# A ring of two PSUM banks for hidden products, projections and outputs, with the hidden products gated and squared in place

## The diff under test

The two banks become one ring. The 3 projections of a head, its experts' z, the 2 output chunks and the transposed gates use them alternately, in the order in which TensorE comes to them (`USERS`), and each waits until the user two places before it is done with its bank. An expert's z is gated in its bank, squared in its bank, and its low half is subtracted from there. So a bank with a z is free when that low half is written, and no longer when it is gated. The scratch tiles `e_t` and `e_sq` are gone. The upper half of v is copied to scratch instead of to `x` and `mixed`.

The orders of the three engines are new. TensorE computes the output's first chunk ahead of `norm(h, 0)`, `norm(h, 1)` ahead of the fourth expert, and the last two projections of the next head directly after each other. VectorE takes the low half of a head's last expert before the next head begins, and ScalarE takes `y_high(h, 1)` within its head. The router's weights are loaded ahead of those of v, and one more piece of weights is split ahead of the loop.

```diff
+def users(h):
+
+    f = fills(h)
+    z = [[("z", e)] if e is not None else [] for e in f]
+    outs = [[("out", KC * (h - 1) + chunk)] if h else [] for chunk in range(KC)]
+    p = [[("qk", 3 * (h + 1) + turn)] if h + 1 < HKV else [] for turn in range(REP + 1)]
+    turn = [("turn", 0)] if h == 0 else []
+    return z[0] + z[1] + turn + outs[0] + z[2] + outs[1] + z[3] + p[0] + z[4] + p[1] + p[2]
+
+
+LAST_OUT = KC * (HKV - 1)
+USERS = ([("qk", turn) for turn in range(REP + 1)] + [user for h in range(HKV) for user in users(h)]
+         + [("z", TAIL[0]), ("out", LAST_OUT), ("z", TAIL[1]), ("out", LAST_OUT + 1)])
+USER = {user: n for n, user in enumerate(USERS)}
...
-        def proj_bank(h, turn):
-
-            return z_ps if h == 0 and turn == 1 else proj_ps
+        def bank(kind, n):
+
+            return ring_ps[:, 2 + USER[kind, n] % 2]
...
+            def wait_bank(kind, n):
+
+                last = USER[kind, n] - 2
+                if last >= 0:
+                    was, of = USERS[last]
+                    pe.wait_ge({"qk": qk_ready, "z": ex0.h_split, "out": out_added, "turn": rt_copied}[was], of + 1)
+
             def project(h, turn):
                 n = TURNS[turn]
                 if turn == 0:
                     wait_w(pe, "qk", h)
                     pe.wait_ge(xn_ready, HALVES)
-                if h == 0:
-                    after(pe, qk_ready, turn - 1)
-                elif turn:
-                    pe.wait_ge(qk_ready, 3 * h + turn)
-                else:
-                    after(pe, out_added, KC * (h - 1))
-                if h == 1 and turn == 0:
-                    pe.wait_ge(rt_copied, 1)
+                wait_bank("qk", 3 * h + turn)
                 for k in range(KC):
                     at = (k * (REP + 1) + n) * DH
-                    mm = product3(pe, proj_bank(h, turn), w(w_hi, "qk", h, at), w(w_lo, "qk", h, at),
+                    mm = product3(pe, bank("qk", 3 * h + turn), w(w_hi, "qk", h, at), w(w_lo, "qk", h, at),
                                   xn_hi[:, k], xn_lo[:, k], k == 0, k == KC - 1)
...
             def output(h, chunk):
                 pe.wait_ge(wc_ready, h + 1)
-                if chunk:
-                    pe.wait_ge(out_added, KC * h + 1)
-                elif h == HKV - 1:
-                    pe.wait_ge(out_added, KC * h)
+                wait_bank("out", KC * h + chunk)
                 for q in range(REP):
                     i = h * REP + q
                     pe.wait_ge(y_ready, i + 1)
                     at = q * D + chunk * P
-                    mm = product3(pe, proj_ps, wc_hi[:, h % WC_SLOTS, at:at + P], wc_lo[:, h % WC_SLOTS, at:at + P],
+                    mm = product3(pe, bank("out", KC * h + chunk), wc_hi[:, h % WC_SLOTS, at:at + P], wc_lo[:, h % WC_SLOTS, at:at + P],
                                   y_hi[:, i % Y_SLOTS], y_lo[:, i % Y_SLOTS], q == 0, q == REP - 1)
...
             def z_first(e):
-                after(pe, ex0.gated, e)
+                wait_bank("z", e)
                 wait_w(pe, "e0", e)
                 for k in range(KC):
-                    mm = product3(pe, z_ps, w(w_hi, "e0", e, k * P), w(w_lo, "e0", e, k * P),
+                    mm = product3(pe, bank("z", e), w(w_hi, "e0", e, k * P), w(w_lo, "e0", e, k * P),
                                   xn_hi[:, k], xn_lo[:, k], k == 0, k == KC - 1)
...
+            decay_sums()
             values(1, [0])
-            decay_sums()
-            values(1, [1])
             turn_g()
             for h in range(HKV):
                 f, last = fills(h), h == HKV - 1
                 scores(h, 0)
                 scores(h, 1)
                 if h == 0:
-                    values(1, [2])
+                    values(1, [1])
                 fill(f[0])
                 scores(h, 2)
                 scores(h, 3)
                 if h == 0:
-                    values(1, [3])
+                    values(1, [2])
                 fill(f[1])
                 if h == 0:
-                    pe.wait_ge(qk_ready, REP + 1)
-                    turn_gates(0, weight0, proj_ps)
+                    values(1, [3])
+                    wait_bank("turn", 0)
+                    turn_gates(0, weight0, bank("turn", 0))
                 scores(h, 4)
+                if h:
+                    output(h - 1, 0)
                 norm(h, 0)
                 weigh(h, 0)
                 scores(h, 5)
-                if h:
-                    output(h - 1, 0)
-                fill_z(f[2])
+                fill(f[2])
                 if h:
                     output(h - 1, 1)
-                fill_out(f[2])
+                norm(h, 1)
+                fill_z(f[3])
+                weigh(h, 1)
+                fill_out(f[3])
                 if not last:
                     project(h + 1, 0)
-                fill(f[3])
-                norm(h, 1)
-                weigh(h, 1)
+                fill(f[4])
                 if not last:
                     project(h + 1, 1)
-                fill(f[4])
-                if not last:
                     project(h + 1, 2)
-            for e in TAIL[:-1]:
-                fill(e)
+            fill(TAIL[0])
             output(HKV - 1, 0)
-            fill(TAIL[-1])
+            fill(TAIL[1])
             output(HKV - 1, 1)
...
             def square_first(e):
                 if e is not None:
                     act.wait_ge(ex0.gated, e + 1)
                     after(act, ex0.used, e - H_SLOTS + 1)
-                    act.activation(h_hi[:, e % H_SLOTS], e_t[:, e % 2], ACT.Square)
-                    after(act, ex0.h_split, e - 1)
-                    act.activation(e_sq[:, e % 2], e_t[:, e % 2], ACT.Square).then_inc(ex0.h_ready, 1)
+                    act.activation(h_hi[:, e % H_SLOTS], bank("z", e), ACT.Square)
+                    act.activation(bank("z", e), bank("z", e), ACT.Square).then_inc(ex0.h_ready, 1)
...
                 square(h, 4)
                 log_norm(h, 0)
                 invert(h, 0)
                 square(h, 5)
                 y_high(h, 0)
+                split_ahead(step + 2)
+                square_first(f[2])
+                split_wc(h)
                 if not last:
                     decays(h + 1)
-                split_wc(h)
-                split_ahead(step + 2)
-                square_first(f[2])
                 split_ahead(step + 3)
+                log_norm(h, 1)
+                invert(h, 1)
+                square_first(f[3])
+                y_high(h, 1)
                 if not last:
                     qk_high(h + 1, 0)
-                square_first(f[3])
                 split_ahead(step + 4)
-                log_norm(h, 1)
-                invert(h, 1)
-                if not last:
-                    qk_high(h + 1, 1)
                 square_first(f[4])
                 split_ahead(step + 5)
                 if not last:
+                    qk_high(h + 1, 1)
                     qk_high(h + 1, 2)
-            y_high(HKV - 1, 1)
...
             def gate_first(e):
                 if e is not None:
                     r = ex0.routed(e)
+                    z = bank("z", e)
                     dve.wait_ge(ex0.z_ready, e + 1)
-                    after(dve, ex0.h_ready, e - 1)
                     if r is None:
-                        dve.tensor_scalar(e_t[:, e % 2], z_ps, 0.0, None, ALU.max).then_inc(ex0.gated, 1)
+                        dve.tensor_scalar(z, z, 0.0, None, ALU.max).then_inc(ex0.gated, 1)
                     else:
                         dve.wait_ge(ex0.g_loaded[r // 2 % 2], 16 * (r // 4 + 1))
-                        dve.scalar_tensor_tensor(out=e_t[:, e % 2], in0=z_ps, scalar=0.0, in1=ex0.e_gate[:, r % 4],
+                        dve.scalar_tensor_tensor(out=z, in0=z, scalar=0.0, in1=ex0.e_gate[:, r % 4],
                                                  op0=ALU.max, op1=ALU.mult).then_inc(ex0.gated, 1)
             def low_first(e):
                 if e is not None:
                     dve.wait_ge(ex0.h_ready, e + 1)
-                    dve.tensor_tensor(h_lo[:, e % H_SLOTS], e_sq[:, e % 2], h_hi[:, e % H_SLOTS].bitcast(F32),
+                    dve.tensor_tensor(h_lo[:, e % H_SLOTS], bank("z", e), h_hi[:, e % H_SLOTS].bitcast(F32),
                                       ALU.subtract).then_inc(ex0.h_split, 1)
...
             for h in range(HKV):
                 f, last = fills(h), h == HKV - 1
                 if h:
-                    y_low(h - 1, 1)
+                    qk_low(h, 2)
                 apply_decay(h, 0)
                 apply_decay(h, 1)
-                if h:
-                    low_first(fills(h - 1)[4])
-                else:
+                if h == 0:
                     route0_weights()
+                gate_first(f[0])
                 a_low(h, 0)
-                gate_first(f[0])
                 a_low(h, 1)
                 apply_decay(h, 2)
                 apply_decay(h, 3)
+                low_first(f[0])
                 if h == 0:
```

(106 more changed lines are left out.)

1 line of the change is left out of this document (removed).

## What the kernel has to compute

```python
# power attention: 8 key/value heads, 2 query heads for each, head size 128, 512 tokens
qk   = einsum(q, k) / sqrt(128)
a    = where(causal, qk**2 * exp(logG_t - logG_s), 0)
y    = (a @ v) / (a.sum(-1) + 1e-6)
s    = y.reshape(T, 16 * 128) @ Wc + bc
# experts: 32 routed (6 of them chosen per token, weight g) and 2 shared, hidden size 128
ffn  = sum_e g_e * (relu(xn @ W1_e.T)**2 @ W2_e.T)  +  relu(xn @ Ws1.T)**2 @ Ws2.T
```

## Baseline

| what | before |
|---|---|
| time, median of 3 runs (lowest to highest) | 418.39 us (418.1 to 419.52) |
| the profiled execution's own time | 420.06 us |
| its span, slowest core | 418.0 us |
| spans of all cores | 411.8 to 418.0 us |
| TensorE (PE) busy in the span | 371.7 us (89%) |
| VectorE (DVE) busy | 262.3 us (63%) |
| ScalarE (ACT) busy | 238.6 us (57%) |
| GpSimd (POOL) busy | 149.7 us (36%) |
| mean granted TensorE clock by core | 0.964 to 0.981 |

### One profiled run, no edit

One profiled execution on the slowest core, in us unless ns is written; L12 is line 12 of the kernel. 1 busy time (PEld: TensorE's weight loads), 2 busy tenths in 40 slices (PEclk: granted clock), 3 DMA queues, 4 the chain that ended last, 5 costly groups with the idle time before them and its releaser, 6 DMA issues.

```text
span 418.0 us, 5108 instructions; the slowest of 8 cores (411.8 to 418.0 us)
## 1 busy us (share of the span) xinstructions
PE 371.7 (89%) x1711; PEld 303.6 (73%) x1711; DVE 262.3 (63%) x468; ACT 238.6 (57%) x437; POOL 149.7 (36%) x161
## 2 busy tenths in 40 slices
PE   5988868979889889898898898898989999999994
PEld 4865647868668778777777786786779778888883
DVE  4675575674764666666665666665566978644434
ACT  3536675665774666666656567564557635454522
POOL 3652264352333315215215135122201525755441
PEclk9888999999989999999998999998999999999999
DMA  5303325305435123223243230331201155546301
GB/s 146 100 3 114 92 62 168 100 12 203 129 73 163 53 100 107 83 100 91 100 103 100 88 102 26 126 101 38 77 0 46 39 154 182 196 134 189 111 2 50
DMA packets 17498, 40.38 MB, mean 97 GB/s; under 512 B 2528, under 2 KB 3264, under 8 KB 17472
## 3 DMA queue, kind: packets, MB, share of 16 engines
q1 hardware_dynamic: 17472, 40.05, 31.7%
HBM read 39.40 MB, written 0.64 MB: 96 GB/s over the span
## 4 chain that ended last, share of the span: by engine, by line
PE 68%; DVE 14%; issue 7%; ACT 6%; DMA 3%; POOL 2%; DVEq 0%; SPq 0%; ACTq 0%; POOLq 0%
PE ring_ps L119 12%; PE ring_ps L121 12%; PE ring_ps L120 12%; PE acc_ps L119 7%; PE acc_ps L120 6%; PE acc_ps L121 6%; DVE ring_ps L1267 3%; DVE h_lo L1319 3%; PE one_ps L119 2%; PE one_ps L594 2%; PE one_ps L120 2%; PE one_ps L121 2%; PE one_ps L593 2%; DMA scratch<-in_x_tok 1%; DMA w_raw<-in_w_e 1%
## 5 line engine op out<-in xcount | busy, mean ns | idle before, releaser
L1518 POOL TENSOR_TENSOR w_lo<-w_raw,w_hi 128x512 fp32r<-128x512 f32 (+2 forms) x65 | 92.0, 1425 | 142.9 <-ACT w_hi L823 142.9
L119 PE MATMUL ring_ps<-xn_hi,w_hi 128*128 128x512 f32 (+1 forms) x208 | 81.8, 393 | 2.5 <-DVE qk_lo L1257 2.5
L121 PE MATMUL ring_ps<-xn_hi,w_lo 128*128 128x512 f32 (+1 forms) x208 | 81.0, 389 | 0.0
L120 PE MATMUL ring_ps<-xn_lo,w_hi 128*128 128x512 f32 (+1 forms) x208 | 80.9, 389 | 0.0
L893 ACT ACTIVATE a_hi<-ring_ps 128x512 fp32r<-128x512 f32 (+2 forms) x48 | 25.1, 524 | 47.6 <-DVE ring_ps L1267 47.6
L823 ACT ACTIVATE w_hi<-w_raw 128x512 fp32r<-128x512 f32 (+1 forms) x69 | 48.7, 709 | 4.4 <-DMA w_raw<-in_w_e 4.4
L119 PEld LDWEIGHTS ring_ps<-xn_hi,w_hi 128*128 128x128 f32 x208 | 39.8, 191 | 10.1 <-DVE qk_lo L1257 2.7
L121 PEld LDWEIGHTS ring_ps<-xn_hi,w_lo 128*128 128x128 f32 x208 | 39.5, 190 | 8.2
L120 PEld LDWEIGHTS ring_ps<-xn_lo,w_hi 128*128 128x128 f32 x208 | 39.6, 191 | 7.2
L1319 DVE TENSOR_TENSOR h_lo<-scratch,h_hi 128x512 fp32r<-128x512 f32 x34 | 31.1, 915 | 14.3 <-ACT scratch L919 14.3
L119 PE MATMUL acc_ps<-h_hi,w_hi 128*128 128x512 f32 x68 | 29.6, 436 | 9.3 <-DVE h_lo L1319 8.9
(11 more groups left out here) (235 smaller groups left out, 832.9 us busy)
## 6 DMA issues: line engine op xcount, KB each, us to landing
scratch<-gates SPq DMA_DIRECT2D x24, 512.0 KB, 5.2
w_raw<-in_w_e SPq DMA_DIRECT2D x34, 256.0 KB, 2.7
w_raw<-in_w_e SPq DMA_DIRECT2D x20, 384.0 KB, 3.4
w_raw<-in_w_qk SPq DMA_DIRECT2D x8, 384.0 KB, 4.8
wc_raw<-in_w_c SPq DMA_DIRECT2D x8, 256.0 KB, 4.3
scratch<-g_rows SPq DMA_DIRECT2D x7, 256.0 KB, 3.4
w_raw<-in_w_v SPq DMA_DIRECT2D x4, 256.0 KB, 4.2
w_raw<-in_w_mix SPq DMA_DIRECT2D x3, 256.0 KB, 3.1
```

The lines of the kernel that those rows point to most:

```text
L119: pe.matmul(out, w_hi, x_hi, start=first, stop=False)
L120: pe.matmul(out, w_hi, x_lo, start=False, stop=False)
L121: return pe.matmul(out, w_lo, x_hi, start=False, stop=last)
L1518: ins = pool.tensor_tensor(w_lo[:, p % W_SLOTS, there], w_raw[:, p % RAW_SLOTS, there], w_hi[:, p % W_SLOTS, there].bitcast(F32), ALU.subt ...
```

## Timing with the edit

The kernel now needs 4.6% less time.

| | before | after |
|---|---|---|
| time, median | 418.25 us (417.44 to 419.52, 4 runs) | 399.13 us (398.22 to 400.19, 4 runs) |
| ratio, 95% interval | | 0.9541 (0.9507 to 0.9575) |
| profiled span, slowest core | 418.0 us (core 5) | 396.2 us (core 0) |
| mean span of the 8 cores | 414.4 us | 394.4 us |
| mean granted clock of the 8 cores | 0.973 | 0.985 |

The account below looks back on a forecast made before the run. The prediction took TensorE to bound the kernel in the loop over the heads. Its terms summed as 418.4 - 14.7 - 4 + 3.5 + 2 = 405.2 us; it predicted 405 us, between 399 and 413.

Parts of the forecast that it names:

- TensorE bounds the heads, and its waits are the gain: Loop over the heads, 60 to 270 us: TensorE's own list nearly always runs, and its waits there sum to 21.5 us.
- the opening: Part before the loop over the heads: predicted to change little, with no term in the sum.
- The 2.1 us wait of the second output chunk, 14.7 us in seven heads, goes: Output projection: the second chunk takes the ring's other bank, so its 2.1 us wait goes whole in seven heads, 14.7 us.
- 4 us of the wait for the last expert's low half: End of a head: VectorE subtracts before the head ends, which takes 4 of the 6.4 us wait.
- 3.5 us for z's longer hold: Last projection of a head waits for the bank z keeps longer: 0.5 us in each of seven heads, 3.5 us added.
- 2 us more behind it: First scores have less cover for their splits behind back-to-back projections; with waits appearing behind those removed, 2 us added.
- The strongest way to be slower: Late weight split stalls several bank users, 3 us in each of eight heads, giving about 424 us; chance of slower 0.08.

## Afterwards

### Why the time and its direction were right, and where the reasons were not

**What made the kernel faster.** The main cause is the order of the output projection's two chunks on TensorE and VectorE. With that order alone, in the old banks, the kernel took 406.06 us: 13 of the 19 us. The ring with the old order of all engines made the kernel slower, 432.3 us against 419.11. The remaining 7 us were seen only with the ring and all the new orders together: the new orders in the old banks took 410.65 us, the ring with them 399.13. Which of the other order changes the ring needs was not run.

**The time.** It came out at 399.13 us, at the very edge of the range of 399 to 413 us. That the range held was in part luck: the largest term was right for a wrong reason, and a term of about 5 us was missing.

**TensorE bounds the heads, and its waits are the gain: right.** The heads' loop shrank by 18.8 us, of which 15.5 us were TensorE's idle time. The second layer and the opening hardly moved.

**The 2.1 us wait of the second output chunk, 14.7 us in seven heads, goes: right in size, wrong in its reason.** The prediction said that the ring gives the second chunk the other bank, so that it need not wait for VectorE to add the first. It does not. The ring alternates over all users, and between the chunks stands one z, so both chunks have the same bank; this could have been read from the list of users in the diff. With the ring and the old order the wait was still there, 11.1 us in six heads. It went because TensorE now computes the first chunk ahead of the head's norm and VectorE adds it at once: the addition ended at 139.65 us, the second chunk began at 145.22 us. With this order alone put back in the changed kernel a wait returned in every head, 0.86 us long, and the kernel took 406.57 us.

**4 us of the wait for the last expert's low half: it went whole, but was no gain in the one run that tried it without the ring.** The 6.4 us at `acc_ps` between 60 and 270 us are gone. Yet where the early low half was added to the output segment's new order in the old banks, the time stayed at 406.06 us: the wait for the low half fell by 6.2 us and 4.2 us of waits for the low half of `a` appeared. With the ring the early low half is not a choice: the last projection needs that bank, and the next head comes behind it.

**3.5 us for z's longer hold, and 2 us more behind it: about right.** In the changed kernel the ring's waits were 4.7 us for an expert's low half and 4.5 us for a projection's, in 60 to 270 us, where the kernel before had 2.5 us for a projection's: 6.7 us more, against 5.5 forecast. The last projection of a head waited 0.78 us in five of seven heads where I had put 0.5 in all. The 2 us were put on the first scores, and these did not wait at all; the projection ahead of the last waited instead, 0.64 us in four heads, for the split of the one before. The two projections back to back are what the ring is for: in one bank the second waited 1.41 to 1.85 us in each head.

**The term that was missing is the clock.** The sum said 13.2 us. In the heads, on the mean of the cores, TensorE idled 15.5 us less, and all but idle time and clock took 2.3 us more, and 15.5 - 2.3 = 13.2 us. That this is the forecast's figure is a coincidence: the idle time fell by more than the forecast's 13.2 us, and what makes up the 2.3 us was not found. The other 5.6 us (about 5 by the 0.45 worked out below) are stretches in which TensorE ran at half its clock. The profile of before shows one after a wait for the output bank that ended at 121.46 us (stretch, length, busy times and counts of TensorE, its weight load, VectorE, ScalarE and GpSimd, granted clock, DMA share, GB/s):

```profile
117.00:120.00 3.00, 2.37 (x11) 1.63 (x9) 2.83 (x5) 0.70 (x2) 0.00 (x0) 1.00 0.29 71
120.00:123.00 3.00, 1.54 (x6) 1.32 (x7) 2.35 (x4) 3.00 (x8) 1.18 (x4) 0.96 0.00 0
123.00:126.00 3.00, 3.00 (x8) 2.32 (x7) 2.08 (x2) 2.09 (x5) 2.91 (x3) 0.50 0.00 0
126.00:129.00 3.00, 3.00 (x14) 2.43 (x13) 1.01 (x3) 0.60 (x1) 1.32 (x1) 0.97 0.78 188
```

```profile
121.46 0.47 PE L119 MATMUL ring_ps<-y_hi,wc_hi 128*128 128x512 f32 x1 [2.09 <-issue]
...
123.06 0.63 PE L119 MATMUL acc_ps<-h_hi,w_hi 128*128 128x512 f32 x1
...
124.34 0.63 PE L119 MATMUL acc_ps<-h_hi,w_hi 128*128 128x512 f32 x1
...
126.57 0.40 PE L119 MATMUL ring_ps<-xn_hi,w_hi 128*128 128x512 f32 x1
...
127.27 0.39 PE L119 MATMUL ring_ps<-xn_hi,w_hi 128*128 128x512 f32 x1
```

From 123 to 126 us TensorE is always busy, at 0.50, which is 1.2 instead of 2.4 GHz, and three matmuls of 512 columns take 1.28 us there (starts at 123.06 and 124.34) and 0.70 us soon after (126.57 and 127.27), a loss of 0.58 in 1.28 us, or 0.45. On the mean of the cores such stretches cost 6.2 us in the heads before and 0.6 us after. They stayed, at 5.3 and 6.2 us, in the two experiments with waits of 1.8 us or more in most heads (all new orders in the old banks; the ring with the old orders). They fell to 1.2 to 1.9 us in the three in which the waits that recur in each head are 1.1 us or less (the output segment's order alone, the same with the low half early, the changed kernel with that segment put back).

The traces of all cores say more. In the kernel before, each of the 29 low stretches in the heads began no later than 1.5 us behind the end of a wait of 2.1 to 2.5 us, and none followed one of the waits of 1.1 us. Past 70 us, behind the first head, it had 24 of them on its eight cores, and the two experiments with long waits had 12 and 21. The changed kernel and the three experiments with short waits had none there; what they had left lies at the 1.9 to 3.0 us wait of their first head, but for one at the end of one core's opening. So a removed wait of 2 us went with more than itself: with the output segment's new order alone, 8.6 us less idle came with 5.0 us less at the low clock. That the long waits cause the lower clock is what seven kernels agree on, not something that a run with nothing else changed has shown; and of the 64 waits of over 2 us in the kernel before, fewer than half were followed by one. The Trainium skill describes such a pattern, in "TensorE: Matmul & The Clock Gate", section "A second HAM failure mode: psum-queue depth-cycling": in a bf16 kernel that cycles through PSUM banks, TensorE idles briefly but often between groups of matmuls and goes to and fro between its two clock levels. This case's traces agree, with the numbers above.

**The strongest way to be slower** was named as a late weight split that stalls several users of the ring in turn, at about 424 us. No run shows that. A ring can cost as much in another way: with the ring and the old orders of all engines TensorE waited 20.0 us for low halves of z, and the kernel took 432.3 us. With the new orders, in which VectorE takes each z's low half soon after its gate, these waits were 4.7 us; which part of the new orders does it was not run by itself.

### What to carry to other kernels

Before crediting a new buffer, write down who holds it before and after each user: a ring of two with three users in a cycle gives the third the first one's bank, and the wait stays. A wait on a shared bank can often be removed by moving its reader and writer apart in the engines' lists, which needs no bank; a ring that holds buffers longer then pays only if the lists are reordered with it. And where TensorE's granted clock dips in the stretch of a recurring wait, count those dips among what the wait costs, as a range, since removing the wait may give them back.

### What the runs showed of the hardware that was not expected

The low half of z reads two SBUF operands before and one SBUF and one PSUM operand after. Its durations in the whole kernel (ns: minimum, median, maximum) in the trace of before:

```profile
L1319 DVE TENSOR_TENSOR h_lo<-scratch,h_hi x34: 681/684/1594, 46.7 to 302.9; 128x512 fp32r<-128x512 f32 x34
```

and of after:

```profile
L1322 DVE TENSOR_TENSOR h_lo<-ring_ps,h_hi x34: 679/691/694, 43.7 to 280.5; 128x512 fp32r<-128x512 f32 x34
```

The median is nearly the same, but the slow ones are gone, and the busy time of this line fell from 31.1 to 23.4 us. One slow case in the trace of before:

```profile
160.41 1.30 POOL L1518 TENSOR_TENSOR w_lo<-w_raw,w_hi 128x512 fp32r<-128x512 f32 x1
160.67 1.59 DVE L1319 TENSOR_TENSOR h_lo<-scratch,h_hi 128x512 fp32r<-128x512 f32 x1 [0.79 <-ACT scratch L919]
```

GpSimd's subtraction ran from 160.41 to 161.71 us. VectorE's began inside it, at 160.67 us, and ended only at 162.26 us, 0.55 us after GpSimd's, so most of its work seems to have been done behind it. The maxima of the other kernels fit: 1595, 1596 and 1078 ns in the three with z in SBUF, 693 ns in both others with z in its bank. The Trainium skill says in the "GPSIMD Engine Reference", section "Key points", that GpSimd shares its SBUF interfaces with VectorE and contends with VectorE's instructions that have two SBUF inputs. The traces agree: 1594 ns at most with two SBUF inputs, 694 ns with one. No run here separates what this alone is worth in time.
